# A selective scan's products with C and the sum over its states, made by the vector engine instead of GpSimd and TensorE

## What was changed

The vector engine makes the product with C one step behind the scan, and adds it to a running sum `ysum` in SBUF two steps behind. The product of a block's first state is written straight into the sum. TensorE's additions and GpSimd's products are gone; the last step of a block's y reads the sum from SBUF instead of PSUM. GpSimd keeps its chain, paced by the scan.

```diff
@@ buffers and signals
-        st, hc = rb("st", [P, RING, T]), rb("hc", [P, RING, T])
+        st, hc, ysum = rb("st", [P, RING, T]), rb("hc", [P, 2, T]), rb("ysum", [P, 2, T])
...
-        ya_ps = signal("ya_ps", STEPS)
...
-        dug_ok, hc_ok = signal("dug_ok", NC), signal("hc_ok", STEPS)
+        dug_ok, hc_ok, y_ok = signal("dug_ok", NC), signal("hc_ok", STEPS), signal("y_ok", STEPS - NC)
@@ tensor engine, mixer
-                def add(i):
-                    c, n = divmod(i, NS)
-                    if n == 0:
-                        if c:
-                            wait1(y_fin, c)
-                        else:
-                            wait1(dtp_out, NC)
-                    wait1(hc_ok, i + 1)
-                    ya_ps.by(mm(ps[:, 7, :], ident[:], hc[:, i % RING, :], start=(n == 0), stop=(n == NS - 1)))
-
-                def slot(i):
-                    if i is None:
-                        return
-                    c, n = divmod(i, NS)
-                    if c == 0 or n < 2 or n > 3:
-                        if i >= 2:
-                            add(i - 2)
-                    elif n == 3:
-                        for k in range(2):
-                            add(NS * c + k)
-
-                def end():
-                    add(STEPS - 2)
-                    add(STEPS - 1)
-
-                return come_in, x_dbl, delta, slot, end
+                return come_in, x_dbl, delta
@@ tensor engine, first_attention and second_attention (every call of slot and end goes)
-                    for i in steps_of(u):
-                        slot(i)
...
-                        if ahead:
-                            slot(head_slot(h, 0))
...
@@ vector engine, mixer
+                def product(i):
+                    c, n = divmod(i, NS)
+                    wait1(scan_ok, i + 1)
+                    hc_ok.by(tt(hc[:, n % 2, :] if n else ysum[:, c % 2, :], st[:, i % RING, :], bcr[:, i % RING, 1, :], ALU.mult))
+
+                def add(i):
+                    c, n = divmod(i, NS)
+                    if n:
+                        wait1(hc_ok, i + 1)
+                        if n > 1:
+                            wait1(y_ok, (NS - 1) * c + n - 1)
+                        y_ok.by(tt(ysum[:, c % 2, :], ysum[:, c % 2, :], hc[:, n % 2, :], ALU.add))
+
                 def finish(c):
-                    wait1(ya_ps, NS * (c + 1))
+                    if c == NC - 1:
+                        product(STEPS - 1)
+                        add(STEPS - 2)
+                        add(STEPS - 1)
+                    wait1(y_ok, (NS - 1) * (c + 1))
                     wait1(dug_ok, c + 1)
-                    y_fin.by(stt(uc[:, c, :], uc[:, c, :], dskip[:, c:c + 1], ps[:, 7, :], ALU.mult, ALU.add))
+                    y_fin.by(stt(uc[:, c, :], uc[:, c, :], dskip[:, c:c + 1], ysum[:, c % 2, :], ALU.mult, ALU.add))
...
                     scan_ok.by(nc.vector.tensor_tensor_scan(st[:, i % RING, :], dA[:, i % AHEAD, :], dBu[:, i % 2, :], 0.0,
                                                             ALU.mult, ALU.add))
+                    if i:
+                        product(i - 1)
+                    if i > 1:
+                        add(i - 2)
                     if n == 0 and c + 1 < NC:
                         absolute(c + 1)
@@ GpSimd, mixer, slot
-                    pool.wait_ge(bc_in[i % RING], r * (16 * per_row(RING, i)) + 16 * uses(RING, i))
-                    wait1(scan_ok, i + 1)
-                    if i >= RING:
-                        wait1(ya_ps, i - RING + 1)
-                    hc_ok.by(tt(hc[:, i % RING, :], st[:, i % RING, :], bcr[:, i % RING, 1, :], ALU.mult))
                     if c + 1 < NC:
                         for k in range(CHAIN + 1):
                             if chain_slot(k) == n:
+                                if k % 2 == 0:
+                                    wait1(scan_ok, i + 1)
                                 chain(c + 1, k)
```

More of the change, by code:

```diff
@@ L525, in project1, with first_attention @@
                 v1_ps.by(last)
-            def first_attention(wait, wait1, r, steps_of, slot, end):
+            def first_attention(wait, wait1, r):
                 wait1(q1T_out, HB)
@@ L595, in first_attention @@
                 scales1(UNITS - 1)
-                end()
                 wait1(attn1T_out, NT)
@@ L613, in second_attention @@
             def second_attention(wait, wait1, r, ahead):
-                come_in, x_dbl, delta, slot, _ = mixer(wait, wait1, r + 1)
+                come_in, x_dbl, delta = mixer(wait, wait1, r + 1)
                 def turn_hidden(t):
@@ L730, in second_attention @@
                         pt2_ps.by(flip(h, 3, 5, T - P))
-                        if ahead:
-                            slot(head_slot(h, 1))
                         wait(pt2a_out, 2 * h + 1)
@@ L740, in second_attention @@
                             project(5 + 2 * c, t, t, q2_ps)
-                            if ahead:
-                                slot(gap_slot(c, t))
                     wait(rd2_out, last_head + 1)
@@ L751, in second_attention @@
                                               lambda k: wring[:, j % SLOTS, k, :], G2))
-                        if ahead and c + 1 == KV:
-                            slot(gap_slot(c, t))
             def router(wait):
@@ L773, in _ @@
             wait, wait1 = waits(pe, fixed(-1))
-            come_in, x_dbl, delta, slot, end = mixer(wait, wait1, 0)
+            come_in, x_dbl, delta = mixer(wait, wait1, 0)
             for c in range(NC):
@@ L780, in _ @@
                 delta(c)
-            first_attention(wait, wait1, 0, lambda u: unit_steps(u, False), slot, end)
+            first_attention(wait, wait1, 0)
             with pe.Fori(0, B - 1) as b:
@@ L787, in _ @@
                 router(wait)
-                _, _, _, slot, end = mixer(wait, wait1, b + 1)
-                first_attention(wait, wait1, b + 1, lambda u: unit_steps(u, True), slot, end)
+                first_attention(wait, wait1, b + 1)
             restart()
```

## The computation

```python
# x, ctx: [4, 512, ...]; d_inner = 512, d_state = 16
x = silu(conv1d(ctx @ in_proj_w.T) + conv_b)
dt_low, Bm, Cm = split(x_proj_w @ x)
dt = softplus(dt_low @ dt_proj_w.T + dt_proj_b)
def step(state, inp):                    # over the 512 tokens
    d, b, c, u = inp
    state = state * exp(d[..., None] * A) + (d * u)[..., None] * b[:, None, :]
    y = einsum('bdn,bn->bd', state, c)   # product with C, sum over 16 states
    return state, y
y = (scan(step) + D * x) * silu(z)
```

## The kernel as it stood

| | |
|---|---|
| time, median of three (range) | 2810.88 us (2809.93 to 2812.23) |
| profiled execution: time, span | 2814.49 us, 2812.6 us |
| TensorE, busy | 2246.1 us (80%) |
| VectorE, busy | 1592.5 us (57%) |
| ScalarE, busy | 954.8 us (34%) |
| GpSimd, busy | 925.0 us (33%) |

### Profiler output for the unedited kernel

One profiled execution on the slowest core, in us unless ns is written; L12 is line 12 of the kernel. 1 busy time (PEld: TensorE's weight loads), 2 busy tenths in 40 slices (PEclk: granted clock), 3 DMA queues, 4 the chain that ended last, 5 costly groups with the idle time before them and its releaser, 6 DMA issues. The chain is left out here.

```text
span 2812.6 us, 31833 instructions
## 1 busy us (share of the span) xinstructions
PE 2246.1 (80%) x8079; PEld 1162.3 (41%) x8080; DVE 1592.5 (57%) x2487; ACT 954.8 (34%) x2343; POOL 925.0 (33%) x854
## 2 busy tenths in 40 slices
PE   2676779889898889889978889998899834888870
PEld 0232234444444444445434444443455522445440
DVE  3298875778667667774865777667544420111116
ACT  1243323333455243333723333455233311222210
POOL 0377732536512155544223536512200022000006
PEclk8677689999989989998999999989999967999995
DMA  7133411233332113333212233331100046411127
GB/s 272 73 131 123 146 60 69 83 112 135 116 125 77 69 53 113 112 124 138 99 39 69 83 112 135 124 118 69 59 31 30 1 169 227 144 58 54 52 65 223
DMA packets 109567, 287.74 MB, mean 102 GB/s; under 512 B 14016, under 2 KB 15552, under 8 KB 107216
## 3 DMA queue, kind: packets, MB, share of 16 engines
q1 hardware_dynamic: 104272, 269.00, 27.5%
q0 software_dynamic: 5120, 16.78, 1.8%
HBM read 242.86 MB, written 42.88 MB: 102 GB/s over the span
## 5 line engine op out<-in xcount | busy, mean ns | idle before, releaser
L1432 POOL TENSOR_TENSOR hc<-st,bcr 128x512 f32<-128x512 f32 x256 | 349.7, 1366 | 675.1 <-DVE st L1117 528.0
L1117 DVE TENSOR_TENSOR_SCAN st<-dA,dBu 128x512 f32<-128x512 f32 x256 | 374.2, 1462 | 30.3 <-DVE dBu L1112 0.4
L494 PE MATMUL ps<-hc,ident 128*128 128x512 f32 x512 | 309.7, 699 | 101.5 <-POOL hc L1432 77.1
L456 PE MATMUL ps<-wring,xT 128*128 128x512 f32 x768 | 344.1, 598 | 2.0 <-ACT xT L912 2.0
L456 PE MATMUL ps<-wring,attnT 128*128 128x512 f32 x640 | 281.6, 596 | 10.0 <-DVE attnT L1140 6.3
L1112 DVE TENSOR_TENSOR dBu<-du,bcr 128x512 f32<-128x512 f32 x256 | 214.2, 837 | 59.4 <-POOL du L1419 37.7
L832 ACT ACTIVATE dA<-dtv,a_neg 128x512 f32<-128x512 f32 x256 | 182.5, 720 | 155.6 <-POOL du L1419 95.0
L1785 DVE TENSOR_TENSOR hmid<-gact,ps 128x352 f32<-128x352 f32 x39 | 20.3, 522 | 378.0 <-ACT gact L1713 318.9
L451 PE MATMUL ps<-ident,prob 128*128 128x128 f32 x1280 | 202.1, 287 | 33.4 <-ACT turned L986 28.2
L456 PEld LDWEIGHTS ps<-wring,xT 128*128 128x128 f32 x768 | 144.6, 192 | 182.4 <-issue 179.6
L676 PE MATMUL ps<-kv,qT 128*128 128x512 f32 (+3 forms) x512 | 183.3, 479 | 35.0 <-ACT prob L957 33.5
(11 more groups left out here) (192 smaller groups left out, 3431.1 us busy)
## 6 DMA issues: line engine op xcount, KB each, us to landing
bcr<-bc_scratch SPq DMA_DIRECT2D x256, 512.0 KB, 3.6
wring<-in_qw SPq DMA_DIRECT2D x16, 1024.0 KB, 5.1
wring<-in_ow SPq DMA_DIRECT2D x16, 1024.0 KB, 6.1
wgu<-in_wgu SPq DMA_DIRECT2D x8, 1408.0 KB, 6.7
slot_scratch<-x SPq DMA_DIRECT2D x1, 9984.0 KB, 32.3
xin<-slot_scratch SPq DMA_DIRECT2D x39, 256.0 KB, 2.6
y_scratch<-yo SPq DMA_DIRECT2D x39, 256.0 KB, 2.0
wring<-in_kvw SPq DMA_DIRECT2D x8, 1024.0 KB, 8.5
```

The lines of the kernel that those rows point to most:

```text
L456: last = mm(dst, lhs(k), rhs(k), start=(k == 0), stop=(k == n - 1))
L494: ya_ps.by(mm(ps[:, 7, :], ident[:], hc[:, i % RING, :], start=(n == 0), stop=(n == NS - 1)))
L1117: scan_ok.by(nc.vector.tensor_tensor_scan(st[:, i % RING, :], dA[:, i % AHEAD, :], dBu[:, i % 2, :], 0.0, ALU.mult, ALU.add))
L1432: hc_ok.by(tt(hc[:, i % RING, :], st[:, i % RING, :], bcr[:, i % RING, 1, :], ALU.mult))
```

## On the chip

The edit cost 5.8% of the run time.

The kernel takes 2974.19 us after the change (median of four, 2965.31 to 2977.21), 2810.4 us before in the same comparison: a ratio of 1.058, 95% interval 1.055 to 1.060, so 164 us slower. The profiled execution after took 2975.77 us, its span is 2973.8 us.

The account below looks back on a forecast made before the run. TensorE was taken to pace the second attentions before the change, the vector engine the first row. The first row's 45 us plus 3 x 13 us for later rows made +84 us: 2,895 us, between 2,825 and 2,955.

Parts of the forecast that it names:

- A product and a sum more per step, slower in all: Vector queue: a product each step, a sum in 15 of 16, net about 1.1 us a step; chance of slower 0.84.
- TensorE paces the second attentions, and 53 us shorter it hands the limit to the vector engine: Later rows' second attentions: TensorE, busy 46.1 of 50 us, is the limit; 53 us less makes the vector engine the limit.
- The vector engine's 68 us of idle time in 290 us take in all but 5 of the 48 us that each second attention adds: Later rows' second attentions: 44 steps add 48 us against about 68 us idle; unfilled head-group waits leave about +5 us each.
- First row, +45 us: First row, paced by the vector engine: 64 steps add 70 us, some 25 go into idle time, leaving +45 us.
- Later first attentions, +8 us each: Each later row's first attention: 20 steps add 22 us against 17 us of idle vector time, leaving +8 us.
- A vector operation costs 0.69 us, and 60 us come back because GpSimd works less: Vector engine: products and sums at 0.69 us add 342 us; 60 of 97 us excess in scans and dBu come back.

## Looking back

### Why the prediction had the direction and missed the size

The main cause of the 164 us: the change lengthens the work in the vector engine's queue, and that queue already paced the first row's first attention and the three second attentions that have a scan beside them. Over the run it is busy 224 us longer (1592.5 to 1816.8 us). In those second attentions it is 44.3, 44.7 and 44.7 us longer, and they grew by 39.1, 38.6 and 42.8 us. With the 240 sums alone left out the kernel took 2821.17 us instead of 2974.19, so 153 us of the 164 hang on the second of the two operations that a step got.

- *A product and a sum more per step, slower in all.* Right in direction. The prediction said 2,895 us, at most 2,955; 2974.19 us were measured.
- *TensorE paces the second attentions, and 53 us shorter it hands the limit to the vector engine.* This failed. In the kernel before, TensorE was busy 46.1 of 50 us in such a stretch, but with its additions left out, all else kept, the second attentions lost only 6 to 8 us each (2794.66 us for the whole, where the kernel before took 2809.43). The vector engine paced them already. A high busy share did not mean that TensorE had no room: some 50 us of products less (42 steps of 1.21 us) cut its busy time in the second of them only from 319.9 to 291.1 us. The Trainium skill, "Perfetto Trace Analysis", section "Identifying the Most-Contended Engine", states that matmul busy time is no good measure of how close TensorE is to roofline, its peak, and names the busy share of LDWEIGHTS, the weight loads, among what to use instead. By that share TensorE stood at 24.0 of those 50 us, below the vector engine's 38.3, and the run without the additions agrees.
- *The vector engine's 68 us of idle time in 290 us take in all but 5 of the 48 us that each second attention adds.* This is the step that cost most: 15 us were forecast for three of them, 120.5 measured. The addition came out near the forecast (44.7 us for 44 steps, 1.02 us a step, where 1.1 was said), and there was more idle time than was said, 104.5 us in the second of these stretches, which took 361.1 us. But 45.5 us of it lie in the first 113 us, which hold four of the 44 steps and are as long after the change. The rest grew from 248.5 to 286.9 us, and its idle time went only from 59.0 to 54.7 us. There the queue stands mostly at residual sums and at the maxima behind them, which wait for TensorE, and in program order no scan step lies between these. Over the whole stretch the idle time was 98.4 us after the change, and between 93.7 and 98.4 in four kernels with other vector or TensorE loads. The length is the vector engine's busy time and some 94 to 105 us.
- *First row, +45 us.* Over-sized: 23.4 us. The net addition there was 45.5 us of vector time (229.6 to 275.1) or 0.71 us a step, where 1.1 was said, and some 22 us of it went into idle time, as forecast with 25. More came back than was counted: scans in that stretch fell from 1.66 to 1.23 us, 28 us over 64 of them, and the negated maxima of 2 columns from 0.57 to 0.23 us, 11 us over 32. That the vector engine paces this stretch was right: with GpSimd's chain cut short it had 24.7 us less to do there, and the stretch was 24.1 us shorter.
- *Later first attentions, +8 us each.* The size came out (7.4, 9.0 and 6.5 us), but by luck: in the first of them the vector engine got 14.9 us more, not 22, and 7.5 us of that went into idle time, not 14. What paces these stretches stays open. With products that nothing waits for put back into TensorE's queue they took 5 to 7 us more than in the changed kernel, so TensorE has a part in them.
- *A vector operation costs 0.69 us, and 60 us come back because GpSimd works less.* Two mis-sized terms, partly against each other. The products took 0.67 us but the sums 1.01, 241.1 us instead of 240 x 0.69 = 166. Products and sums together took 159.8 + 10.7 (the products that open a sum) + 241.1 = 411.6 us, and the vector engine is busy 224.3 us longer. About 147 us of the difference came back from shorter operations: 59.5 from the scans (374.2 to 314.7), 42.2 from the negated maxima of the first attentions (65.8 to 23.6), 25.9 from dBu, and smaller ones. The other 40 us or so never were a cost: operations that follow each other overlap in the trace (a product of 0.67 us has the next sum start 0.58 us after its own start), and the prediction priced each by its whole length.

Why a sum takes 1.01 us: the chain on GpSimd, released by the scan, starts during the product, and the sum behind it waits until the chain's operation is done. 72 of the 240 sums meet one and take 1.75 us, the others about 0.7. With 12 of the chain's 14 operations cut from 512 columns to 16 the sums took 0.69 us and the kernel 2892.7 us, so these meetings are 81 us of the 164 (75 us in the sums, 7 in dBu). The Trainium skill, "SBUF — State Buffer", section "Who interferes with whom", states that a vector instruction with two inputs in SBUF contends with a GpSimd instruction that reads SBUF, over a port pair that is an exclusive lock, held by whoever issues first for its whole instruction; the trace agrees, with each of the 72 sums ending 0.54 to 0.56 us behind GpSimd's operation. The meetings are no cause beside the first: they are part of the vector time that the sums added.

The rival, that TensorE's lower clock made the loss, is ruled out for the second attentions. With the sums left out and TensorE's work as light as after the change, the second of them took 363.5 us at 0.93 of the full clock in the mean. With the old load put back as products that nothing waits for, it took 398.4 us at the same 0.93, where the changed kernel took 399.7 us at 0.90. That the idle time of the vector engine could be filled by queueing steps ahead of those waits was not tried.

### What to carry to other kernels

Before you count idle time as room for new work, look at what ends it and what stands in the queue ahead of it: an engine with 28 or 29% idle time in a stretch can still pace it, and then most of each added microsecond is one more (39 to 43 of 44 to 45 us here). Suspect the engine whose idle time lies in a few waits at the same places, not only the one with the highest busy share, and test that by leaving the other engine's work out. A vector operation on two SBUF tiles that stands two places behind a scan, where the scan also releases GpSimd, is priced with GpSimd's operation in it. Price operations that follow each other by the distance of their starts, not by their whole lengths.

### What the runs showed of the hardware that wasn't expected

- The meeting with GpSimd moved rather than left. Before, scans took 1.46 us in the mean; after, 1.23, and the sums 1.01 instead of 0.69. Which operation pays depends on which one stands in the queue when GpSimd has been released.
- Operations of 2 columns paid as well: the negated maxima took 0.51 us in the mean before and 0.19 after. In the first row before, 27 of 32 ended 0.01 to 0.04 us behind a GpSimd operation that was running when they started; with none running they took 0.17 us.
- TensorE's granted clock followed its load. In the first row's first attention its mean was 0.70 with the additions, 0.59 without (in the kernel after, and in the kernel before with the additions left out), and 0.72 with products that nothing waits for in their place. It bought nothing there: the stretch took 319.5 us in the kernel after and 319.7 us with those products. In the later first attentions no run separates the clock from the rest: without the additions the kernel before was 2 to 3 us slower there, at 0.76 instead of 0.92 or 0.93, and the changed kernel with the products put back was slower too, at 0.83 to 0.87 instead of 0.72 to 0.75.
